# First-norm gate products behind the query products, collected by VectorE at place 21 of a slot

**Trace summary.** One profiled execution on the slowest core, in us unless ns is written; L12 is line 12 of the kernel. 1 busy time (PEld: TensorE's weight loads), 2 busy tenths in 40 slices (PEclk: granted clock), 3 DMA queues, 4 the chain that ended last, 5 costly groups with the idle time before them and its releaser, 6 DMA issues.

```text
span 474.5 us, 10016 instructions
## 1 busy us (share of the span) xinstructions
PE 340.7 (72%) x2628; PEld 284.2 (60%) x2628; DVE 365.6 (77%) x1461; ACT 289.6 (61%) x685; POOL 239.8 (51%) x239
## 2 busy tenths in 40 slices
PE   2665967655368725654268888879999999999960
PEld 2342624424246413422157887879999899999860
DVE  5598798999977989999978787765555655699662
ACT  3376567466555574654548568645666566798641
POOL 5000000018468507767274677777777756566560
PEclk9976567577665667675569999999999999999995
DMA  6921010112211211435342224523333325645815
GB/s 159 292 70 27 9 26 11 17 25 56 52 49 37 42 18 35 109 101 108 86 114 63 75 75 130 134 76 85 93 87 93 87 71 157 233 131 169 254 45 155
DMA packets 62230, 43.39 MB, mean 91 GB/s; under 512 B 29137, under 2 KB 56825, under 8 KB 62176
## 3 DMA queue, kind: packets, MB, share of 16 engines
q1 hardware_dynamic: 53728, 28.85, 23.8%
q0 software_dynamic: 6720, 12.97, 9.0%
q10 hardware_dynamic: 1728, 0.94, 0.7%
HBM read 22.09 MB, written 19.91 MB: 89 GB/s over the span
## 4 chain that ended last, share of the span: by engine, by line
PE 41%; DVE 36%; issue 7%; DMA 7%; ACT 5%; DVEq 2%; SPq 1%; POOL 0%; POOLq 0%; ACTq 0%
PE PS L1562 13%; PE PS L1416 5%; DVE U L1316 5%; DVE VV L1306 5%; DVE H_all L1294 4%; PE PS L1546 4%; PE PS L1547 4%; PE PS L1548 4%; DVE stats L831 3%; ACT XN L637 3%; PE PS L1492 3%; PE PS L1407 2%; DMA H_all<-by_token 2%; DMA rows_in<-by_expert 2%; DVEq L1098 2%
## 5 line engine op out<-in xcount | busy, mean ns | idle before, releaser
L593 POOL DMA_INDIRECT by_expert<-XG,place x98 | 115.6, 1180 | 165.6 <-DVE place L992 137.5
L578 POOL DMA_INDIRECT by_token<-osp,target x112 | 118.0, 1053 | 57.0 <-issue 56.4
L715 ACT ACTIVATE hid<-PS,b1c 128x256 f32<-128x256 f32 x224 | 87.7, 475 | 54.5 <-PE PS L1548 53.6
L1562 PE MATMUL PS<-W_s,hid 128*128 x896 | 108.8, 275 | 0.0
L1562 PEld LDWEIGHTS PS<-W_s,hid 128*128 128x128 f32 x896 | 104.6, 192 | 0.0
L1546 PE MATMUL PS<-rows_high,w_high 128*128 128x256 f32 x224 | 68.6, 306 | 8.4 <-DVE rows_low L1116 7.6
L1547 PE MATMUL PS<-rows_low,w_high 128*128 128x256 f32 x224 | 63.6, 284 | 0.0
L1548 PE MATMUL PS<-rows_high,w_low 128*128 128x256 f32 x224 | 63.4, 283 | 0.0
L1416 PE MATMUL PS<-xT,wT 128*128 128x392 f32 x96 | 60.9, 766 | 0.7 <-ACT xT L648 0.7
L1306 DVE SCALAR_TENSOR_TENSOR VV<-H_all 128x98 f32<-128x98 f32 (+3 forms) x206 | 53.1, 279 | 1.0
L1132 DVE TENSOR_TENSOR osp<-PS,b2b 128x256 f32<-128x256 f32 x56 | 23.7, 422 | 38.2 <-PE PS L1562 37.7
(11 more groups left out here) (193 smaller groups left out, 534.6 us busy)
## 6 DMA issues: line engine op xcount, KB each, us to landing
rows_in<-by_expert SPq DMA_DIRECT2D x56, 130.0 KB
H_all<-by_token SPq DMA_DIRECT2D x4, 896.0 KB, 6.7
X<-in_x SPq DMA_DIRECT2D x7, 448.0 KB, 6.2
out<-X SPq DMA_DIRECT2D x6, 448.0 KB, 4.0
xT<-in_L_ffn_W SPq DMA_DIRECT2D x4, 512.0 KB, 4.1
by_token<-osp,target POOLq DMA_INDIRECT x112
xT<-by_token SPq DMA_DIRECT2D x2, 896.0 KB, 9.6
y_rows<-y_cols SPq DMA_DIRECT2D x16, 98.0 KB, 4.2
```

Source lines behind the costliest of these rows:

```text
L578: pool.indirect_dma_start(by_token, bass.IndirectOffsetOnAxis(ap=target[b][:, a:a + 1], axis=0), rows_out[b][:, a, :], None, bounds_check= ...
L593: pool.indirect_dma_start(by_expert, bass.IndirectOffsetOnAxis(ap=place[g % SENDING][:, k, r:r + 1], axis=0), XG[g % SENDING][:, r, :], No ...
L715: nc.scalar.activation(hid[b][:, hb, :], PS[:, UP_BANK + hb, 0:ROWS], ACT.Gelu, bias=b1c[:, bass.ds(e * HB + hb, 1)]).then_inc(gelu_done, 1)
L1562: m = pe.matmul(PS[:, down_bank(j), a * 128:a * 128 + 128], hid[b % 2][:, hb, a * 128:a * 128 + 128], w2_rows[:, bass.ds(first * HB * C + ...
```

**Starting point.**

| | before |
|---|---|
| time, median of 3 runs (lowest to highest) | 479.28 us (478.94 to 479.55) |
| time of the profiled execution | 476.57 us |
| its span in the profile | 474.5 us |
| TensorE matmul busy, share of the span | 340.7 us, 72% |
| VectorE busy | 365.6 us, 77% |
| ScalarE busy | 289.6 us, 61% |
| GpSimd busy | 239.8 us, 51% |
| mean granted TensorE clock | 0.819 |

**Computes.**

```python
x = x + conv(_ln_c(x))            # 4 x 32 x 49 tokens of 128 channels
t = tokens(x)
t = t + ffn(_ln_t(t))

# conv: q, k, v = lif(x @ W.T, w) for three weights; y = (q @ k.T) * scale @ v per image and head
#       y = lif(y);  out = lif(y @ Wp.T + bp)
# lif, over the 4 time steps: h = v + (x - v) * sigmoid(w); s = h >= 1; v = h * (1 - s)
# ffn: gate = softmax(x @ Wg); the two best of 8 experts, weighted:
#      gelu(x @ W1[e] + b1[e]) @ W2[e] + b2[e]
```

**Patch.** In a slot that has first-norm gate products, TensorE now issues them after the second and third projection and the query products, and VectorE's multiply that takes them is set at place 21 and no longer at place 10. The copy of the bias b1, which had shared the place number, stays at place 10.

```diff
-    SHARE1_AT = 10
+    SHARE1_AT = 21
+    B1_AT = 10
...
-                if slot == B1_SLOT and point == SHARE1_AT:
+                if slot == B1_SLOT and point == B1_AT:
                     v.wait_ge(b1_turned, 1)
...
-                n += point == SHARE1_AT and (slot in share1_slot.values() or slot == B1_SLOT)
+                n += point == SHARE1_AT and slot in share1_slot.values()
+                n += point == B1_AT and slot == B1_SLOT
...
-                for g in range(G):
-                    if slot == share1_slot[g]:
-                        logits1(g)
                 if slot == B1_SLOT:
...
                     ring_item(it)
                 if 1 <= slot <= BLOCKS:
                     query(slot - 1)
+                for g in range(G):
+                    if slot == share1_slot[g]:
+                        logits1(g)
                 for k in late_steps[1:-1]:
                     piece_products(k)
                 for it in ring[slot][1]:
```

**After the run.** Change in run time: -2.6%.

The changed kernel took 465.51 us (464.17 to 466.56, 4 runs) against 479.11 us (475.86 to 479.55) before: a ratio of 0.9743 with a 95% interval of 0.9702 to 0.9784. The profiled execution's span fell from 474.5 to 462.1 us, by 12.4.

What follows compares the result with a forecast made beforehand. VectorE was taken to pace the slots. Gains of 1.1 us in slot 3, 1.6 in slot 10 and 3.5 from the other four waits made 6.2, less 0.7 for the last projection: 473.8 us, range 470 to 478.

Steps and rivals of the forecast that it cites:

- slot 3: VectorE's wait of 3.33 us for the gate products was to fall to about 2.2, gaining 1.1 us.
- slot 10: VectorE's wait of 2.63 us for the gate products was to shrink, gaining 1.6 us.
- slot 9: One of the other four waits for the gate products, 0.9 us each, was to vanish entirely.
- slots 1, 5 and 12: The rest of the other four waits for the gate products, 0.9 us each, were to vanish entirely.
- all other slots: Deduction of 0.7 us, for the last projection and its copy ending later and perhaps holding the next slot's first add.
- VectorE is what the slots wait on, and what it gains reaches the end: VectorE's neuron steps set the pace through the slots; pieces start when slots end, so the gain should reach the end.
- VectorE comes to the new place of slot 3 at 57.5: VectorE at place 10 at 52.9, some 4.6 us more to place 21, so it arrives at 57.5.
- The gate products carry their duration with them to the new place: Slot 3's gate products, still 3.15 us long, were to start about 3.5 us later and end near 59.7.
- Only the wait for the gate products matters: The forecast gain came only from VectorE's multiply at L911 waiting for the gate products, 9.5 us over six slots.
- The last projection would end later and hold the next slot, 0.7 us: The last projection and its copy end later and may hold the next slot's first add; 0.7 us taken off.
- The strongest way to slower: Last projection up to 3.15 us later holds six next slots about 2 us each, about 482 us; slower had chance 0.07.

**Why the direction was right and the gain more than twice the forecast.**

The main cause of the outcome: VectorE paces the slots, and the change took away two of its waits, the one for the gate products (9.5 us down to 0.3) and the one for ScalarE's square root (3.5 us down to 0.5; 1.0 in a second execution). Together that is 12.2 us; in the profiled executions the slots end 12.3 us earlier and all that follows moves with them. The forecast had counted the first wait in part and the second not at all.

Point by point, by the lengths of the slots in the two traces (from one start of the spikes to the next):

| | forecast, us | measured, us |
|---|---|---|
| slot 3 | 1.1 | 3.4 |
| slot 10 | 1.6 | 2.7 |
| slot 9 | 0.9 | 3.4 |
| slots 1, 5 and 12 | 2.6 | 2.1 |
| all other slots | -0.7 | +0.7 |
| sum | 5.5 | 12.3 |

- **VectorE is what the slots wait on, and what it gains reaches the end.** Right. Its busy time did not change, and from the end of the slots to the end of the span the two kernels took 246.4 and 246.3 us. That these agree so closely is luck, since a second execution of the changed kernel took 250.5 there.
- **VectorE comes to the new place of slot 3 at 57.5.** Right: that is 9.1 us after the slot's start (the start of the spikes before it), and it came 9.1 us after it.
- **The gate products carry their duration with them to the new place.** Wrong, and the first mis-sized term. The sum took 3.15 us for them in slots 3 and 10 and 2.96 us for the projections ahead of them, as they had been, and so left waits of 2.2 and 1.0 us at place 21. They took 1.71 and 1.70 us there, with no wait. In slot 3 they were to end 11.3 us into the slot and ended at 8.2; of these 3.1 us, 1.4 are their own duration and 1.2 that of the projections (1.74 us). Those durations belonged to the granted clock, 0.50 in those stretches before, and the clock went with the order of the work: behind the projections the products took 1.6 to 1.7 us in all seven slots of the changed kernel's profiled execution, in front, in the kernel before, they took 3.1 in three of them. Over slots 1 to 12 of all the kernels run without added products, one execution each and two of the changed kernel, they took over 3.1 us in 15 of 24 cases in front of the projections and in none of 36 behind them (1.99 at most). With a second, narrow copy added in front they were at 3.14 behind the projections too, in slots 5 and 9 of six; with wide products added in front they were at 1.71 in all six. So with nothing added the higher clock was there every time behind the projections; in front it was there in some executions and not in others, in slot 9 in none of four.
- **What the full clock was worth.** Less than that suggests. With place 21 and the new order in slot 9 alone the products ran at 3.15 us in slots 1, 5, 10 and 12, and the kernel took 465.79 us, the time of the whole change, for in front they are done well before place 21. It was not free: VectorE then began slots 2, 6 and 11 with waits of 1.18, 0.84 and 0.38 us for late copies, which the changed kernel does not have, and the slots ended 1.4 and 1.7 us later than in its two executions. The clock mattered to the forecast because the forecast had the late place in TensorE's list and the slow clock together, which neither execution of the changed kernel had.
- **Only the wait for the gate products matters.** Wrong, the second step, worth 3.0 us. Another wait of VectorE, 3.5 us for the square root of a norm, stood in the same view and was left out. ScalarE does that root behind the copies of the second and third projection, which stood on TensorE behind the gate products. In slot 9 the gate products waited 1.08 us for VectorE's counts of chosen experts (`filled`) and then took 3.12. ScalarE and then VectorE in that slot, before:

```profile
137.50 0.59 ACT L660 ACTIVATE H_all<-PS,sg 128x392 f32<-128x392 f32 x1 [3.54 <-PE PS L1416]
138.80 0.59 ACT L660 ACTIVATE H_all<-PS,sg 128x392 f32<-128x392 f32 x1 [0.72 <-PE PS L1416]
139.29 0.29 ACT L624 ACTIVATE ln<-ln,lneps 128x7 f32<-128x7 f32 x1
```

```profile
139.61 0.20 DVE L881 RECIPROCAL ln<-ln 128x7 f32<-128x7 f32 x1 [1.93 <-ACT ln L624]
```

and after:

```profile
128.26 1.12 ACT L661 ACTIVATE H_all<-PS,sg 128x392 f32<-128x392 f32 x2
129.53 0.30 ACT L625 ACTIVATE ln<-ln,lneps 128x7 f32<-128x7 f32 x1 [0.15 <-DVE ln L825]
```

  Before, ScalarE sat 3.54 us waiting for the second projection and the root came 1.93 us late. After, the copies are done early and ScalarE waits for VectorE's sums. With the place alone (the old order on TensorE) VectorE lost in this slot what it had won at the gate products: it waited 3.46 us for the root, and the kernel took 470.57 us. With the new order in this slot alone that wait was gone and the kernel took 465.79. Putting the root ahead of the copies, with the old order on TensorE, removed that wait, but the kernel still took 469.28 us, for the copies of the last projection then came late in the next slots (1.32 and 1.68 us where there had been no wait). The second of these stands behind products in front at half clock (3.16 us, against 1.73 with the place alone), so the time of that run does not price the root by itself. What the wait was worth shows in the length of slot 9: with place 21 it was 16.3 us in the runs that waited 3.46 us for the root, and 12.8 in those that did not.
- **The last projection would end later and hold the next slot, 0.7 us.** Did not happen: that wait is 1.1 us in one slot before and after. The products were shorter; in slot 3 the last projection behind them ended at 56.2 us and its copy at 56.9, and VectorE's slot at 57.4. The strongest way to slower, 2 us in each of six slots, rested on the same slow products.

The three differences, 3.2 for the waits that did not come, 3.0 for the square root and 0.7, make 6.9; with the 5.5 forecast that is 12.4, against 12.3 in the slots. That they add up so closely owes something to chance: slot 6, which holds no gate products, differs by 0.7 us between two executions of the changed kernel. The two parts of the change need each other. The order alone made the kernel slower (487.13 us, 21.1 us of waits for the gate products); the place alone gave 7.9 us of the 12.3.

Open: why the clock is up at the start of some slots and not of others when the order is the same. With the place alone the products in front took 1.73 us in slots 3 and 10 and 3.1 in 5 and 9, the reverse of before in slots 3, 5 and 10; in slot 1 they took 1.73 in one kernel and 3.16 in another whose code is the same up to slot 9.

**What to carry to other kernels.**

When work moves on an engine, list every wait of the pacing engine and ask of each what stands in line behind the moved work, on the other engines too: here a quarter of the gain came from a square root on ScalarE, two queues away. Durations of TensorE rows at half clock must not be carried to another place in its list; take both levels, and look at what runs ahead of the new place. A move that makes a consumer later and a producer later should be tried in halves: here the order alone made the kernel slower, and the place alone left 4.4 us of the 12.3 behind.

**What was not expected of the hardware.**

A TensorE that is busy nearly all the time did not come to its full clock here. Slot 3 before the change, the gate products (from 53.03 us) and the projections behind them, by stretches of 2 us (length; busy time and count of TensorE's products, its weight loads, VectorE, ScalarE and GpSimd; granted TensorE clock, DMA share, GB/s):

```profile
54.00:56.00 2.00, 2.00 (x11) 2.00 (x11) 0.00 (x0) 1.32 (x6) 0.00 (x0) 0.50 0.00 0
56.00:58.00 2.00, 2.00 (x4) 1.19 (x5) 1.64 (x7) 0.27 (x1) 0.00 (x0) 0.50 0.00 0
58.00:60.00 2.00, 2.00 (x13) 0.79 (x11) 2.00 (x11) 1.28 (x3) 0.00 (x0) 0.50 0.00 0
```

It was at 0.50 from 48 us on, and idle for only 0.41 of those 12 us, with the narrow gate products (14 passes of 8 columns, 3.15 us) in the middle. In the changed kernel, with the projections ahead of the products, the clock was at 1.00 from 52 us on in this slot, and the products took 1.71 us. In slot 9 of two kernels with products added in front of the projections, the gate products behind them took 3.14 us when 14 narrow passes had been added and 1.71 when eight wide passes of 192 columns had been. Which property of the work makes the difference is not shown; each of these is one execution.
